# First attention of a two-layer encoder: the two heads of a pair in one tile, at partitions 0 and 64

**Trace summary.** One profiled execution on the slowest core, in us unless ns is written; L12 is line 12 of the kernel. 1 busy time (PEld: TensorE's weight loads), 2 busy tenths in 40 slices (PEclk: granted clock), 3 DMA queues, 4 the chain that ended last, 5 costly groups with the idle time before them and its releaser, 6 DMA issues.

```text
span 3113.8 us, 46610 instructions
## 1 busy us (share of the span) xinstructions
PE 2902.8 (93%) x14178; PEld 2214.3 (71%) x14178; DVE 2460.6 (79%) x6985; ACT 1553.3 (50%) x3724; POOL 1473.3 (47%) x2111
## 2 busy tenths in 40 slices
PE   6889999898776799999999999999999999999996
PEld 3455555555433688888888888888888888888775
DVE  4666678768643689888888888888888888888886
ACT  2457776777553344444444444444444444444454
POOL 2223444344333155455555555555545555555555
PEclk8999999999877899999999999999999999999999
DMA  4222222221010301101110010111010010101111
GB/s 126 85 73 66 93 69 73 83 88 38 21 68 27 142 28 41 72 28 41 58 41 28 29 71 28 41 58 41 28 72 28 30 69 28 41 28 72 35 41 61
DMA packets 62281, 170.66 MB, mean 55 GB/s; under 512 B 12496, under 2 KB 26064, under 8 KB 51408
## 3 DMA queue, kind: packets, MB, share of 16 engines
q1 hardware_dynamic: 62032, 167.69, 15.7%
HBM read 131.73 MB, written 35.39 MB: 54 GB/s over the span
## 4 chain that ended last, share of the span: by engine, by line
PE 61%; DVE 4%; issue 1%; POOL 1%; ACT 0%; ACTq 0%; POOLq 0%; DVEq 0%
PE psB L1736 52%; PE psB L1819 6%; PE psB L1809 3%; DVE vacc L1599 1%; DVE pTB L1648 1%; DVE room L1599 0%; DVE vacc L1595 0%; DVE nmaxB L1642 0%; DVE rounds L1638 0%; DVE statsC L1705 0%; POOL total L1436 0%; DVE room L1595 0%; ACT late L1549 0%; DVE vsum L1634 0%; ACT pTB L1518 0%
## 5 line engine op out<-in xcount | busy, mean ns | idle before, releaser
L1736 PE MATMUL psB<-whl,rounds 128*128 128x512 f32 x6144 | 1446.1, 391 | 6.2 <-DVE vacc L1599 3.9
L1736 PEld LDWEIGHTS psB<-whl,rounds 128*128 128x128 f32 x6144 | 1148.5, 188 | 247.1 <-DVE vacc L1599 6.5
L1499 ACT ACTIVATE room<-psB,go 128x256 f32<-128x256 f32 x1024 | 422.0, 471 | 350.9 <-PE psB L1736 347.2
L1436 POOL TENSOR_TENSOR total<-room 128x256 f32<-128x256 f32 x256 | 189.2, 739 | 782.6 <-ACT room L1499 772.8
L1599 DVE SCALAR_TENSOR_TENSOR vacc<-psB,gs,vacc 128x128 f32<-128x128 f32 x1536 | 434.9, 342 | 30.3 <-PE psB L1736 28.6
L1436 POOL TENSOR_TENSOR total<-total,room 128x256 f32<-128x256 f32 x512 | 387.9, 758 | 87.2 <-ACT room L1499 30.0
L770 DVE CUSTOM_DVE_ANT_0 psA<-psA,cmask 128x128 f32<-128x128 f32 (+3 forms) x512 | 249.2, 498 | 191.8 <-PE psA L1003 188.8
L1509 ACT ACTIVATE rounds<-vsum 128x128 fp32r<-128x128 f32 x256 | 79.6, 311 | 449.9 <-DVE vsum L1634 449.9
L1003 PE MATMUL psA<-rounds 128*128 128x256 f32 (+2 forms) x512 | 221.3, 439 | 30.8 <-DVE nmx L770 16.4
L593 ACT ACTIVATE room<-psA 128x384 f32<-128x384 f32 (+1 forms) x384 | 196.8, 522 | 101.1 <-PE psA L1025 86.8
L1599 DVE SCALAR_TENSOR_TENSOR room<-psB,go,room 128x256 f32<-128x256 f32 x512 | 222.0, 474 | 27.8 <-PE psB L1736 27.8
(11 more groups left out here) (186 smaller groups left out, 4544.8 us busy)
## 6 DMA issues: line engine op xcount, KB each, us to landing
rounds<-routed_input SPq DMA_DIRECT2D x65, 1024.0 KB, 4.8
rounds<-split_heads SPq DMA_DIRECT2D x384, 64.0 KB, 2.3
room<-in_wf SPq DMA_DIRECT2D x8, 2304.0 KB, 10.1
split_heads<-raw SPq DMA_DIRECT2D x30, 512.0 KB, 2.8
routed_input<-xhl SPq DMA_DIRECT2D x8, 1024.0 KB, 4.1
x_in<-in_x SPq DMA_DIRECT2D x8, 512.0 KB, 4.2
x<-in_x SPq DMA_DIRECT2D x8, 512.0 KB, 4.9
routed_residual<-x SPq DMA_DIRECT2D x8, 512.0 KB, 2.6
```

The costliest lines, as they stand in the source:

```text
L1436: g.tensor_tensor(out=total[:], in0=weighted[:, 0, :] if k == 1 else total[:], in1=weighted[:, k, :], op=ALU.add).then_inc(added, 1)
L1499: a.activation(weighted[:, k, :], ps[:, RING + c % NRING, e * D:(e + 1) * D], ACT.Copy, scale=go[:, t, 2 * pair + e:2 * pair + e + 1]).the ...
L1736: last = mm(out, stationary(s), moving(m), start=(k == 0), stop=(k == n - 1))
```

**Timings so far.**

- median of 3 runs: 3115.82 us (3113.61 to 3116.97)
- profiled execution: 3115.56 us, span 3113.8 us
- TensorE busy, whole span: 93%, granted clock 0.968
- stretch 200 to 800 us: TensorE 88 to 93% busy in each 100 us, VectorE 70 to 78%, ScalarE 70 to 73%, granted clock 0.95 to 1.00
- stretch 800 to 1000 us: TensorE 75% and 64% busy, granted clock 0.84 and 0.74
- L1003, the 512 maxima products: first begins at 28.4 us, last at 781.3 us
- L1003 waiting for the loads of the heads, 200 to 900 us: 3.7 us in 7 waits

**Reference program.**

```python
B, T, C = (8, 512, 256)
q = split_heads(x @ Wq + bq)      # [B, 16, T, 16]
k = split_heads(x @ Wk + bk)
att = jnp.einsum('bhtd,bhsd->bhts', q, k) * (1.0 / math.sqrt(Dh))
att = jnp.where(causal, att, -jnp.inf)
att = jax.nn.softmax(att, axis=-1)
o = jnp.einsum('bhts,bhsd->bhtd', att, v)
```

**Change tried.** The two heads of a pair now share one 128-partition tile: head 0 in rows 0 to 48, head 1 in rows 64 to 112 (three slots of 16 and the row of the maxima). The maxima and score products take those 49 rows alone. The slots of each head are loaded separately, so the transfers of a pair's load are 14, six of 16 rows and one of a single row for each head; the maxima of a pair go in with two transfers. Turning the maxima, the scores and the weighing come one place later, so that scores are 15 places behind the maxima and the two products of one place belong to different heads. The ones of the key tile are set by one fill.

```diff
-MROW = 64
+HALF = P // 2
+MROW = 3 * HD
...
-LOADED = 7 * 16
+LOADED = 14 * 16
...
-        q4, k4 = kept["rounds"][:, 0:2 * WINDOW], kept["rounds"][:, 2 * WINDOW:]
+        q4, k4 = kept["rounds"][:, 0:WINDOW], kept["rounds"][:, WINDOW:2 * WINDOW]
...
-        TURN_AT, SCORE_AT = 9, 14
-        WEIGH_AT, WEIGHED_AT = 30, 37
+        TURN_AT, SCORE_AT = 10, 15
+        WEIGH_AT, WEIGHED_AT = 31, 38
...
-                    first = 2 * (g % WINDOW)
-                    for tile, which, parts in ((q4, 0, (0, 1, 0)), (k4, 1, (0, 0, 1))):
-                        for slot, part in enumerate(parts):
-                            src = dram["qk"][which, part].rearrange("(r i d) t -> r d i t", i=2, d=HD)[pair]
-                            sp.dma_start(tile[HD * slot:HD * (slot + 1), first:first + 2, :].bitcast(F32),
-                                         src).then_inc(heads_loaded[g % WINDOW], 16)
-                    sp.dma_start(q4[MROW:MROW + 1, first:first + 2, :].bitcast(F32),
-                                 k4[MROW + 1:MROW + 2, first:first + 2, :].bitcast(F32)).then_inc(heads_loaded[g % WINDOW], 16)
+                    for i in range(2):
+                        for tile, which, parts in ((q4, 0, (0, 1, 0)), (k4, 1, (0, 0, 1))):
+                            for slot, part in enumerate(parts):
+                                row = HALF * i + HD * slot
+                                head = HD * (2 * pair + i)
+                                sp.dma_start(tile[row:row + HD, g % WINDOW, :].bitcast(F32),
+                                             dram["qk"][which, part, head:head + HD, :]).then_inc(heads_loaded[g % WINDOW], 16)
+                        row = HALF * i + MROW
+                        sp.dma_start(q4[row:row + 1, g % WINDOW, :].bitcast(F32),
+                                     q4[row + 1:row + 2, g % WINDOW, :].bitcast(F32)).then_inc(heads_loaded[g % WINDOW], 16)
...
-                    sp.dma_start(q4[MROW:MROW + 1, first:first + 2, :].bitcast(F32), mrow[:, g % 2, :].bitcast(F32)).then_inc(m_loaded[g % 2], 16)
+                    for i in range(2):
+                        row = HALF * i + MROW
+                        sp.dma_start(q4[row:row + 1, g % WINDOW, :].bitcast(F32),
+                                     mrow[NT * i:NT * (i + 1), g % 2, :].bitcast(F32)).then_inc(m_loaded[g % 2], 16)
...
-                    bank, head = ps[:, MXB[count % 2], :], 2 * (g % WINDOW) + i
-                    mm(bank[:, 0:columns], q4[:, head, qt * P:(qt + 1) * P], k4[:, head, 0:columns], start=True, stop=True).then_inc(mx_ps, 1)
+                    bank, rows = ps[:, MXB[count % 2], :], slice(HALF * i, HALF * i + MROW + 1)
+                    mm(bank[:, 0:columns], q4[rows, g % WINDOW, qt * P:(qt + 1) * P], k4[rows, g % WINDOW, 0:columns], start=True, stop=True).then_inc(mx_ps, 1)
...
-                    keys, queries = k4[:, 2 * (g % WINDOW) + i, :], q4[:, 2 * (g % WINDOW) + i, :]
+                    rows = slice(HALF * i, HALF * i + MROW + 1)
+                    keys, queries = k4[rows, g % WINDOW, :], q4[rows, g % WINDOW, :]
```

More of the change, by code:

```diff
@@ L407, in heads_in @@
                     else:
-                        sp.wait_ge(cleared, 3)
-                    first = 2 * (g % WINDOW)
-                    for tile, which, parts in ((q4, 0, (0, 1, 0)), (k4, 1, (0, 0, 1))):
-                        for slot, part in enumerate(parts):
-                            src = dram["qk"][which, part].rearrange("(r i d) t -> r d i t", i=2, d=HD)[pair]
-                            sp.dma_start(tile[HD * slot:HD * (slot + 1), first:first + 2, :].bitcast(F32),
-                                         src).then_inc(heads_loaded[g % WINDOW], 16)
-                    sp.dma_start(q4[MROW:MROW + 1, first:first + 2, :].bitcast(F32),
-                                 k4[MROW + 1:MROW + 2, first:first + 2, :].bitcast(F32)).then_inc(heads_loaded[g % WINDOW], 16)
+                        sp.wait_ge(cleared, 2)
+                    for i in range(2):
[8 more added lines that the diff above has]
+                                     q4[row + 1:row + 2, g % WINDOW, :].bitcast(F32)).then_inc(heads_loaded[g % WINDOW], 16)
             def shifts_in(b, r):
@@ L457, in _ @@
             for i in range(2):
-                sp.wait_ge(m_loaded[i], 16 * B * PAIRS // 2)
+                sp.wait_ge(m_loaded[i], 32 * B * PAIRS // 2)
             sp.wait_ge(split_stored, 64 * B - 32)
@@ L475, in _ @@
             g_.memset(q4[:].bitcast(F32), 0.0).then_inc(cleared, 1)
-            g_.memset(k4[:].bitcast(F32), 0.0).then_inc(cleared, 1)
+            g_.memset(k4[:].bitcast(F32), 1.0).then_inc(cleared, 1)
             g_.memset(cmask[:], 0.0).then_inc(const_p, 1)
@@ L485, in _ @@
             pool.wait_ge(const_g, 1)
-            g_.memset(k4[MROW:MROW + 1].bitcast(F32), 1.0).then_inc(cleared, 1)
-            pool.wait_ge(cleared, 3)
             def causal(b, r):
@@ L580, in attention @@
                     if g >= 2:
-                        act.wait_ge(m_loaded[g % 2], 16 * (g // 2))
+                        act.wait_ge(m_loaded[g % 2], 32 * (g // 2))
                     a.activation(mrow[:, g % 2, :], ps[0:MAXIMA, bank_of_turn(g), 0:P], ACT.Copy).then_inc(nm_ready, 1)
@@ L1019, in scores @@
                     if s == 0:
-                        pe.wait_ge(m_loaded[g % 2], 16 * (g // 2 + 1))
+                        pe.wait_ge(m_loaded[g % 2], 32 * (g // 2 + 1))
                     take(bank_of_score(g, s))
                     bank = ps[:, bank_of_score(g, s), :]
-                    keys, queries = k4[:, 2 * (g % WINDOW) + i, :], q4[:, 2 * (g % WINDOW) + i, :]
+                    rows = slice(HALF * i, HALF * i + MROW + 1)
+                    keys, queries = k4[rows, g % WINDOW, :], q4[rows, g % WINDOW, :]
                     if blk < 2:
```

**Predicted.** TensorE was taken to set the pace in the first 790 us, about 90% busy. Waits of 160 us, less 25 side by side, less 20 caught up, plus 20 for clock: about 135 us slower, 3250 us, between 3165 and 3320 us.

**Effect.** The kernel now needs 11.9% more time.

The changed kernel takes 3485.48 us (median; 3484.61 to 3497.7) against 3116.31 us, a ratio of 1.119 with a 95% interval of 1.117 to 1.121: 369 us slower.

A forecast was written before the change was run, and what follows sets the result against it.

The forecast's parts named there:

- Side by side: Maxima and score products of different heads overlapping on TensorE: at most 51 us saved in 64 pairs, counted as 25 us.
- the clock: TensorE's clock falling in the pauses made by waits for loads: about 20 us added.
- The load: Each pair's load of 14 transfers, started a place later, makes TensorE wait 2.5 us: 160 us over 64 pairs.
- Catching up: Shorter waits elsewhere, as VectorE and ScalarE catch up during the pause, give back some 20 us.
- The way to the other side: Case of a faster kernel: 16-row transfers issued in half the time, loads in time, about 3080 us; faster had 5%.

**Why the prediction was wrong.**

The prediction was 135 us slower, 3165 to 3320 us; measured were 369 us. The direction and its first reason, loads that come too late, held. Side by side had the wrong sign, and the clock was far too small a term.

**What set the time.** The largest part was that the loads of the heads came too late. With the same 14 transfers, 49-row products and later scores, but six buffers and loads issued eight places ahead, the kernel took 3271 us instead of 3485: 215 of the 369 us. The next 103 us came with the 49-row products: with all 128 rows again, on top of that, it took 3167 us. The last 50 us stayed even then. Through both of the first two steps runs the clock of TensorE, which fell behind the waits and among the 49-row products.

**The load (forecast: 2.5 us a pair, 160 us of waits).** It was counted from 14 issues, the landing, and a start one place later. After the change TensorE waited 183.5 us for loads, 13.8 us before, so 170 us more: this step was right in its mechanism and its sum, which came from 58 waits of 3.2 us on average and not from 64 of 2.5 us. Each half makes waits by itself: 14 transfers in the kernel before made it 134 us slower, the later places alone 57 us, though part of the 57 us are longer waits for ScalarE's exponentials. Three buffers and a lead of four places had just held one load of 3.2 us of issues and 1.9 us of landing.

**Side by side (forecast: 25 us gained).** This is the step that failed. The overlap itself came: the two products of a place start within 0.1 us, and with both belonging to one head, so that they can't overlap, the kernel with early loads was 29 to 42 us slower, 29 us at an equal clock. What was put at nothing is the step between a 49-row product and the 128-row products around it. At full clock the next product then starts when the one before has about left the array: 0.43 and 0.42 us after that began, where two 128-row products of 512 columns can follow each other by 0.23 us. The Trainium skill says so outright (TensorEngine Tiling (Array Packing), Key Properties): "Changing tiling mode (not just tile) drains the TensorE". The trace agrees, with these distances. Instead of a gain of 25 us, the 49-row products cost 103 us, the overlap already counted. Set against the kernel with 128 rows product by product, by the distances between starts in the two traces, 33 us of them arise where both kernels have 2.4 GHz: 93 us lost at changes of form, 50 us gained side by side, and small differences. Some 74 us arise where only the kernel with 49 rows stands at 1.2 GHz.

The kernel before already had changes of form, from a 512-column score product to the weighing products of 32 columns. From start to start they took 0.32 and 0.33 us (L1025 at 518.43 and 520.31 us, L1040 at 518.75 and 520.64 us), never less than 0.32 us at full clock, where 128-row products often stood 0.23 us apart. That was a hint and no more, since half of those also take 0.33 us or longer.

**The clock (forecast: 20 us).** This term was mis-sized the most. Between the first and the last maxima product the granted clock was 0.96 before and 0.76 after, that is, 61 us at 1.2 GHz before and 527 us after; behind a wait of 4.72 us eight products took 3.78 us where they take 1.99 us at full clock. By the same comparison the changed kernel lost 73 us to the kernel with loads in time where only the changed one stood at 1.2 GHz, and that one lost the 74 us named above to the kernel with 128 rows. So about 145 us, an estimate, are the clock's, where 20 were forecast. The forecast took the clock to fall in pauses alone; with the pauses gone it was still 0.84 with 49-row products, and 0.94 with 128 rows. The Trainium skill (TensorE: Matmul & The Clock Gate, Part 1) calls the throttled state the default, released by activity. The trace agrees: with the pauses filled by extra products the clock stood at 0.92, with the same 49-row products. What in the 49-row form lowers it, the gaps, the rows or two products at once, stays open.

**Catching up (forecast: 20 us given back).** No run measures it by itself. With loads in time 174 us of waits and 73 us of slow clock went, yet only 215 us were gained, so some 30 us, an estimate, had been given back during the waits: about what was forecast.

**Not in the forecast: the rest.** With loads in time and 128 rows there are still 50 us more than before. The score products waited 16.5 us for the transfers of the maxima, two a pair now and queued behind 14 others, where the kernel before showed no such wait, and 21.2 us for ScalarE's exponentials instead of 8.6 us. That leaves some 20 us open; the stretch also has 103 us at 1.2 GHz, where the kernel before has 61 us, so the clock can have a share in it.

**The way to the other side** was that 16-row transfers would be issued in half the time. They weren't: six of them hold the queue 2.63 us, six of double size held it 2.64 us.

**To carry to other kernels.**

Price a tiled product together with its neighbours: where products of two forms alternate in one queue, count the changes of form, and let the overlap pay for them before calling it a gain. Look at the granted clock as well as at the waits: here it fell with TensorE busy 92% of the time. Price a transfer by its issue on the queue that has to be in time, not by its bytes, and count the places between the event that frees the buffer and the first use. When a change halves a buffer's size, take the room for more buffers in the same step.

**What the runs showed of the hardware.**

- SyncE's issue of one transfer held it about 0.44 us whether it moved 32 KB or 64 KB (six in 2.63 and 2.64 us; another six of 32 KB took 2.89 us).
- Two products on rows 0 to 48 and 64 to 112 start at the same time (614.91 us both). A change between 49-row and 128-row products cost about 0.2 us each way in the closest case. Over all at full clock that could be compared with 128-row products in the same places, it cost 0.23 us on average into the 49-row form (279 changes, 63.0 us) and 0.11 us out of it (228 changes, 24.7 us).
- The granted clock of the stretch was 0.76 with 49-row products and 183.5 us of waits for loads, 0.84 with 49-row products and 9.3 us of such waits, 0.92 with 49-row products and the pauses filled, 0.89 with 128-row products and 125.7 us of waits, and 0.94 with 128-row products and 9.3 us. The busy share of the profile doesn't order them: TensorE was busy 92% at 0.84 and 87% at 0.94.
- Executions of one kernel can differ in the clock: the kernel with early loads and both products of a place from one head took 3299.94 us at a mean clock of 0.933 over the whole span and 3345.46 us at 0.917.
